# Attention's last round: GpSimd joins no probabilities, TensorE sums each step directly

### What does this kernel compute?

```python
qh, kh, vh = heads(layernorm(x) @ Wq.T), heads(ctx @ Wk.T), heads(ctx @ Wv.T + bv)
scores = einsum('bhsd,bhtd->bhst', qh, kh) / sqrt(32)
mask = triu(ones((S, S)), k=0) with mask[0, 0] = False
probs = softmax(where(mask, -inf, scores))
x = x + (probs @ vh) @ Wo.T + bo
logits = einsum('bgtd,des->bgtes', layernorm(x) in groups of 32, controller) + tie
perm = logits == max over the 32 tokens of a group
inner = relu(dispatched(perm) @ f1 + bias)
x = x + combined((inner @ f2), perm)
```

### Which lines change?

In the last round (it == NIT - 1) GpSimd makes no joins. TensorE makes the product with the ones for every step, also 5, 7, 9 and 11, straight from p_t. The count of a finished step then comes from the sums in every step, and ScalarE no longer waits for a join before it writes a slot of the last round again. The other 15 rounds are as before.

```diff
--- before.py
+++ after.py
@@ -1240,7 +1240,7 @@
                             half = 1 if k == 4 else 0
                             if it - half >= 0:
                                 divide(it - half, half)
-                        if k in FULL_AFTER:
+                        if k in FULL_AFTER and it < NIT - 1:
                             join(it, FULL_AFTER[k])
                 router.gpsimd_tiles(pool)
                 divide(NIT - 1, 1)
@@ -1464,7 +1464,7 @@
                     if u == 0 and it * NS + k >= SLOTS_P:
                         act.wait_ge(step_done, it * NS + k - SLOTS_P + 1)
                         old = (it * NS + k - SLOTS_P) // NS, (k - SLOTS_P) % NS
-                        if old[1] in FULL:
+                        if old[1] in FULL and old[0] < NIT - 1:
                             act.wait_ge(joined, (old[0] * JOINS + max(1, FULL.index(old[1]))) * HG)
                     act.activation(pt[:, k % SLOTS_P, u * m:(u + 1) * m, 0:w],
                                    bank[:, RINGS["score", n][0], 0:m * w].rearrange("p (m w) -> p m w", m=m), ACT.Exp,
@@ -1598,17 +1598,18 @@
                         mm = pe.matmul(bank[h * HD:(h + 1) * HD, OB, c0:c0 + w], vt[it % SLOTS][:, j, h * HD:(h + 1) * HD],
                                   pt[:, k % SLOTS_P, h, 0:w], start=(k in (0, 4)), stop=(k in (3, NS - 1)),
                                   tile_position=(0, h * HD), skip_group_check=True)
-                    if k in FULL[:-1]:
+                    if k in FULL[:-1] and it < NIT - 1:
                         mm.then_inc(step_done, 1)
                     if k in (3, NS - 1):
                         mm.then_inc(values_done, 1)
 
                 def sums(it, k):
                     c0, w = SPAN[k][0] - CH * STEPS[k][0], SPAN[k][1]
+                    from_joined = k == FULL[-1] and it < NIT - 1
                     for h in range(HG):
-                        if k == FULL[-1]:
+                        if from_joined:
                             pe.wait_ge(joined, (it * JOINS + JOINS - 1) * HG + h + 1)
-                        of = p_sum[:, h] if k == FULL[-1] else pt[:, k % SLOTS_P, h, 0:w]
+                        of = p_sum[:, h] if from_joined else pt[:, k % SLOTS_P, h, 0:w]
                         mm = pe.matmul(bank[h * HD:(h + 1) * HD, DB, c0:c0 + w], ones[:], of,
                                        start=(k in (0, 4)), stop=(k in (3, NS - 1)),
                                        tile_position=(0, h * HD), skip_group_check=True)
@@ -1705,7 +1706,7 @@
                         full_width(it, g)
                         for k in group:
                             values(it, k)
-                            if k not in FULL[:-1]:
+                            if k not in FULL[:-1] or it == NIT - 1:
                                 sums(it, k)
                 pe.wait_ge(mx_read, NIT * NC)
                 pe.wait_ge(m_row_ready, 2 * NIT)
```

### What did one profiled run look like?

The page is one execution under the profiler, slowest core; times in us unless marked ns, Lnnn a source line. Parts: engine busy times, 40 slices in busy tenths (PEclk is TensorE's granted clock), DMA queues, the critical chain, the costliest instruction groups (busy, mean ns, idle before and its releaser), DMA issues.

```text
span 1172.5 us, 29018 instructions
## 1 busy us (share of the span) xinstructions
PE 1111.3 (95%) x11456; PEld 782.7 (67%) x11456; DVE 864.6 (74%) x2202; ACT 599.6 (51%) x1108; POOL 534.5 (46%) x738
## 2 busy tenths in 40 slices
PE   7999999999999999999999999998999987878895
PEld 6787888887565565565556556553788877765664
DVE  7756776665678878878878878883788877756566
ACT  4322222223566666666666666666344445356683
POOL 1000000010777778877777777878656530002333
PEclk9999999999999999999999999999999999998898
DMA  8979898768766455556665455522799956744765
GB/s 291 315 252 294 290 320 279 255 226 228 199 145 132 111 118 117 115 134 145 145 145 114 116 119 116 118 76 73 238 316 306 316 204 203 225 122 144 217 172 170
DMA packets 179398, 223.44 MB, mean 191 GB/s; under 512 B 10176, under 2 KB 105920, under 8 KB 179264
## 3 DMA queue, kind: packets, MB, share of 16 engines
q1 hardware_dynamic: 179264, 221.62, 65.1%
HBM read 143.69 MB, written 77.63 MB: 189 GB/s over the span
## 4 chain that ended last, share of the span: by engine, by line
PE 85%; DVE 3%; DMA 3%; issue 3%; ACT 2%; POOL 2%; SPq 1%; DVEq 0%; POOLq 0%; ACTq 0%
PE p_bank L1559 14%; PE p_bank L1579 12%; PE p_bank L1598 11%; PE p_bank L1636 7%; PE p_bank L1638 7%; PE p_bank L1637 7%; PE p_bank L1612 7%; PE p_bank L719 4%; PE p_bank L737 3%; PE p_bank L695 3%; PE p_bank L388 2%; PE p_bank L353 2%; PE p_bank L351 2%; PE p_bank L352 2%; PE p_bank L680 2%
## 5 line engine op out<-in xcount | busy, mean ns | idle before, releaser
L1469 ACT ACTIVATE p_t<-p_bank 128x512 f32<-128x512 f32 (+1 forms) x608 | 303.4, 590 | 123.1 <-PE p_bank L1579 119.8
L1332 DVE CUSTOM_DVE_ANT_0 tried<-p_bank,ban 128x512 bf16<-128x512 f32 (+3 forms) x512 | 229.4, 487 | 92.4 <-PE p_bank L1559 92.3
L1559 PE MATMUL p_bank<-k_stack,q_stack 96*128 96x512 f32 (+3 forms) x768 | 233.9, 364 | 1.2 <-ACT p_t L1469 0.9
L1579 PE MATMUL p_bank<-q_stack,k_stack 97*128 97x512 f32 (+3 forms) x768 | 217.3, 352 | 1.7 <-DMA q_stack<-m_row 1.2
L1559 PEld LDWEIGHTS p_bank<-k_stack,q_stack 96*128 96x128 f32 x768 | 135.6, 189 | 73.3 <-issue 33.5
L1598 PE MATMUL p_bank<-p_t,v_tile 128*32 128x512 f32 (+3 forms) x1536 | 163.8, 494 | 4.4 <-POOL p_t L1216 3.9
L1335 DVE TENSOR_REDUCE mx_ab<-p_bank 128x1 f32<-128x512 f32 x256 | 163.7, 683 | 0.0
L1227 POOL TENSOR_TENSOR p_sum<-p_sum,p_t 128x512 f32<-128x512 f32 x128 | 160.5, 1291 | 0.0
L1216 POOL TENSOR_SCALAR_AFFINE_SELECT p_t<-p_t 128x128 f32<-128x128 f32 (+2 forms) x288 | 103.3, 363 | 118.8 <-ACT p_t L1469 111.0
L1579 PEld LDWEIGHTS p_bank<-q_stack,k_stack 97*128 97x128 f32 x768 | 133.1, 189 | 30.7 <-ACT p_t L1469 7.8
L561 POOL TENSOR_TENSOR kept_o_sum<-kept_o_sum,kept_x_in 128x512 f32<-128x512 f32 x30 | 38.4, 1282 | 176.5 <-ACT kept_o_sum L593 172.1
(11 more groups left out here) (135 smaller groups left out, 2101.2 us busy)
## 6 DMA issues: line engine op xcount, KB each, us to landing
q_stack<-q_hi SPq DMA_DIRECT2D x64, 256.0 KB, 6.3
k_stack<-k_hi SPq DMA_DIRECT2D x30, 512.0 KB, 9.7
kept_f<-in_f SPq DMA_DIRECT2D x20, 512.0 KB, 4.9
x_in<-in_x SPq DMA_DIRECT2D x8, 1024.0 KB, 9.9
x_t<-in_x_t SPq DMA_DIRECT2D x8, 1024.0 KB, 8.5
k_hi<-k_hi_s SPq DMA_DIRECT2D x8, 1024.0 KB, 5.7
k_lo<-k_lo_s SPq DMA_DIRECT2D x8, 1024.0 KB, 7.7
v_rows<-v_out SPq DMA_DIRECT2D x8, 1024.0 KB, 7.9
```

Source lines behind the costliest of these rows:

```text
L1332: dve.tensor_tensor_reduce(scrap, got, ban0[:] if i == 0 else ban[:, CH - w:CH], 1.0, -3e38, ALU.add, ALU.max, to[:, col:col + 1]).then_in ...
L1469: act.activation(pt[:, k % SLOTS_P, u * m:(u + 1) * m, 0:w], bank[:, RINGS["score", n][0], 0:m * w].rearrange("p (m w) -> p m w", m=m), AC ...
L1559: pe.matmul(bank[:, to, 0:w], qs[it % SLOTS][0:R, i * P // CH, h, i * P % CH:i * P % CH + P], ks[it % SLOTS][0:R, h, t0:t0 + w], start=Tru ...
L1579: mm = pe.matmul(bank[:, to, h % m * w:(h % m + 1) * w], ks[slot][0:R + 1, h, j * P:(j + 1) * P], qs[slot][0:R + 1, sh, h, CH - w:CH], sta ...
```

### How long did it take before?

| what | before |
|---|---|
| median of 3 runs | 1172.27 us |
| lowest, highest | 1170.58, 1173.08 us |
| span of the profiled execution | 1172.5 us |
| PE busy | 1111.3 us, 95% |
| DVE busy | 864.6 us, 74% |
| ACT busy | 599.6 us, 51% |
| POOL busy | 534.5 us, 46% |
| chain that ended last | PE 85%, POOL 2% |

### What happened to the run time?

About level: a run takes 0.38% less time than it did.

| | before | after |
|---|---|---|
| median | 1172.35 us (20 runs) | 1168.83 us (20 runs) |
| lowest, highest | 1166.66, 1181.70 us | 1162.60, 1174.19 us |
| ratio after to before | | 0.9962, 95% interval 0.9945 to 0.9978 |
| span of the profiled execution | 1172.5 us | 1165.5 us |
| POOL busy | 534.5 us | 518.6 us |

The kernel became faster by 0.38% (0.22 to 0.55%), which is 4.5 us (2.6 to 6.4 us); 5.5 us was forecast. The medians alone lie 3.5 us apart. The two profiled spans differ by 7.0 us, more than the change is worth, because executions of one kernel scatter over 11 us and more. A stretch within the trace is steadier.

What follows compares the result with a forecast made beforehand. In the last round GpSimd's joins, not TensorE, were taken to set the pace: 8.4 us removed (3.86, 3.5, about 1) less 2.9 us added gives 5.5 us net, so 1172.3 - 5.5 = 1166.8 us, range 1164.5 to 1169.0 us.

Steps and rivals of the forecast that it cites:

- GpSimd bounds the round's end and TensorE waits for it: Last attention round: TensorE waits for GpSimd's joins, 1.22 us each, four to a step; the join chain ends at 822.98.
- 3.86 us for the mask: TensorE before step 10's values: 3.86 us removed, because the mask stood in GpSimd's queue behind four joins.
- 3.5 us in the last sums: Last sums on TensorE, which read p_sum: they would end at 820.5 instead of 824.0, 3.5 us removed.
- about 1 us among the scores: Scores of steps 10 and 11, 2.48 us: about 1 us of gaps removed, since ScalarE stood 2.20 us for p_sum.
- ScalarE's exponentials of step 11: Last round: they now wait for TensorE's sums of step 7, but still finish before TensorE comes to them.
- three direct sums at 0.97 us each: Added on TensorE in the last round: direct sums for steps 5, 7 and 9, 2.9 us together.
- the other way out of the round: Last sums feed d_sb copy, inversion and product o_n at 826.67, whose store and reload routing's fourth tile awaits; moves alike.
- the additions into xb no longer compete: GpSimd's three additions into xb, now done early, no longer compete with the other way out of the round.
- the shift reaches the end: Routing and experts follow with no fixed start, so the 5.5 us reach the end: 1172.3 to 1166.8 us.
- a way to lose: TensorE's clock sinks, or something not moved sets routing's start: 2.9 us added, 1175.2 us; slower by over 0.2%: chance 0.03.

### Why was the prediction right, and where its terms were off?

The main cause of the gain: in the last attention round GpSimd's queue, and not TensorE, set the end. It had twelve joins of 1.2 to 1.5 us to make. TensorE waited 3.86 us for the mask of step 10, queued behind eight of them, and then for the last four, which end at 822.98, before its last sums could end and routing begin at 824.01. GpSimd's rows in the timeline of the kernel before show that its queue had no gap there:

```profile
812.54 4.95 POOL L1227 TENSOR_TENSOR p_sum<-p_sum,p_t 128x512 f32<-128x512 f32 x4
817.44 0.63 POOL L1216 TENSOR_SCALAR_AFFINE_SELECT p_t<-p_t 128x512 f32<-128x512 f32 x1
818.04 4.94 POOL L1227 TENSOR_TENSOR p_sum<-p_sum,p_t 128x512 f32<-128x512 f32 x4
822.94 3.77 POOL L205 TENSOR_TENSOR xb<-xb,bo_row 128x512 f32<-128x512 f32 x3
```

Without the joins TensorE goes from the last turn of the row maxima to routing's first product in 25.4 us where it took 31.4 us, and repeats of both kernels gave the same two numbers. The kernel became faster by 4.5 us (interval 2.6 to 6.4; 3.5 us between the medians); 5.5 us had been forecast.

Point by point ("the turn" is TensorE's last transposition of the row maxima, at the start of the last round):

- The prediction said that GpSimd bounds the round's end and TensorE waits for it. Right. With the mask of step 10 moved ahead in GpSimd's queue and the joins left in place, TensorE's wait moved from the mask to the joined sums (5.05 us there) and the stretch was 33.3 us, not shorter: what counts is when the queue ends, not which item TensorE waits for.
- The prediction took off 3.86 us for the mask, 3.5 us in the last sums and about 1 us among the scores, 8.4 us together. Measured, by starts of the same products in the two traces: 4.05 us from step 9 to step 10 (the 3.86 us and 0.19 us around it), 3.62 us from step 10's values to routing's first product (5.89 to 2.27 us), 0.83 us among the scores of steps 10 and 11, which went from 2.48 to 1.65 us. That is 8.5 us. ScalarE's exponentials of step 11 did end ahead of TensorE's need, by 1.36 us, as the prediction had said.
- The prediction added three direct sums at 0.97 us each, 2.9 us. This term was mis-sized: a full-width step takes 0.86 us when another of its kind follows, and the 0.97 us had been read across the change to another form of product (from values to scores). With no joins in any round, 15 rounds came out 39.2 us longer, 0.87 us a step. Three steps are 2.6 us, and the net is 8.5 - 2.6 = 5.9 us of stretch instead of 5.5 us.
- The prediction said that the other way out of the round (the last copy of the sums, the inversion, the last division, its store and the reload of the result) moves alike, and that the additions into xb no longer compete. Right, and needed: the division moved from 34.1 to 28.1 us behind the turn. With direct sums but the twelve joins still made, TensorE left the round 1.8 us early, the division stayed at 34.2 us, and routing ended at 170.7 us as before (170.8 us): nothing gained. So an earlier TensorE alone, with the division left in its place, was worth nothing there.
- The prediction said that the shift reaches the end. To the end of routing it does: 170.8 and 170.3 us in two profiles of the kernel before, 164.9 and 164.5 us in two of the kernel after, 5.9 us less in the mean. Behind that it stays open. The same code took from 201.0 to 210.6 us there in 13 profiles, whatever the kernel, with a granted clock that varied between 0.85 and 1.00 over 70 us stretches; what sets its length is not shown. The whole-time gains of 4.5 us and, in a second set of runs, 3.2 us (0.8 to 5.5) lie below 5.9 us; the first interval (2.6 to 6.4) holds it and the second stops short of it, so whether something is given back is not shown.
- The prediction had no word on TensorE's clock except as a way to lose. In the kernel before it was 0.57 of full speed for 4 us behind the 3.86 us wait, and values of step 11 took 1.5 us instead of 0.86. It cost nothing: with products thrown away in that wait the clock stayed at 1.00 and the stretch was 31.5 us. The sum came out right because it counted from starts to the joins' end, under which the slow products were hidden; that was luck, since the prediction does not speak of it. In the versions between before and after it would have been a real term, 1.5 us where step 11 alone was summed directly (30.3 us, and 28.8 us with the wait filled).

### What carries over to other kernels?

When an engine waits twice for one helper within a stage, price the helper's whole queue to its end, and ask for every other exit that the same queue feeds: moving an item within the queue gave nothing (33.3 us instead of 31.4), and freeing one exit of two gave nothing either (routing ended at 170.7 us instead of 170.8). Work moved to the engine that is full costs its full price (0.87 us a step in the 15 full rounds), so such a change pays only in the round where that engine idles. Read the price of an operation from two starts of the same form next to each other, at full clock, and where runs scatter by more than the effect, compare a stretch of the trace that repeats to 0.1 us.

### What did the runs show of the hardware?

- TensorE's granted clock fell to 0.50 around single waits of 3.5 to 5.2 us (3.49 us with direct sums, the joins made but unread, and the additions into xb on VectorE; 3.86 us in the kernel before with step 11 alone summed directly; 5.05 us with only step 10's mask moved ahead; 5.17 us with only the additions into xb on VectorE): a full-width step took 1.71 us in place of 0.86 us. The rows of 2 us each show 1.00 again from 4 to 6 us after the products had resumed. With direct sums and the joins made but unread, where products stood idle for 2.17 us and weight loads for 3.08 us, it was 0.50 too, from 816.4 to 818.4 us. Where nothing else ends later, such a wait therefore costs more than its length.
- GpSimd and VectorE slow each other when VectorE adds or subtracts two tiles. In the kernel before, VectorE's three splits of o took 4.54 us beside GpSimd's joins; after, with GpSimd idle, they took 1.90 us. GpSimd's four joins beside the splits took 5.92 us, against 4.95 us with VectorE idle. With the joins on VectorE instead, its four additions took 2.50 us while GpSimd was idle and 4.21 us beside GpSimd's masks, division and additions. The Trainium skill (GPSIMD Engine Reference, "Key points") says that GpSimd shares its SBUF interfaces with VectorE and that they contend where a VectorE instruction has two SBUF inputs; the trace agrees, by a factor of up to 2.4.

```profile
804.43 1.90 DVE L259 TENSOR_TENSOR o_lo<-o_raw,o_hi 128x512 fp32r<-128x512 f32 x3 [2.25 <-ACT o_hi L223]
```
```profile
806.16 4.54 DVE L259 TENSOR_TENSOR o_lo<-o_raw,o_hi 128x512 fp32r<-128x512 f32 x3 [2.25 <-PE p_bank L1598]
804.24 5.92 POOL L1227 TENSOR_TENSOR p_sum<-p_t 128x512 f32<-128x512 f32 x4 [0.28 <-ACT p_t L1469]
```

The first fence is the timeline of the kernel after, the second that of the kernel before.
